# Masks of the third and fourth query tile added on VectorE instead of TensorE

**Profile.** The page is one execution under the profiler, slowest core; times in us unless marked ns, Lnnn a source line. Parts: engine busy times, 40 slices in busy tenths (PEclk is TensorE's granted clock), DMA queues, the critical chain, the costliest instruction groups (busy, mean ns, idle before and its releaser), DMA issues.

```text
span 402.8 us, 11549 instructions
## 1 busy us (share of the span) xinstructions
PE 389.5 (97%) x4318; PEld 301.2 (75%) x4318; DVE 327.0 (81%) x751; ACT 288.4 (72%) x557; POOL 305.9 (76%) x298
## 2 busy tenths in 40 slices
PE   7899999999999999999999999999899999999992
PEld 6666777777777777777777777777688888888882
DVE  2798898888789898788989788988839768788774
ACT  2598888888888788897888889898854444444440
POOL 2278768877776879997689998889896528778684
PEclk9999999999999999999999999999999999999997
DMA  8829977899988999998798886898997222333430
GB/s 183 236 40 173 182 134 132 156 166 144 175 149 132 149 165 159 151 170 133 134 173 163 166 156 133 154 183 174 194 186 188 80 81 82 87 118 86 118 93 26
DMA packets 178710, 57.43 MB, mean 143 GB/s; under 512 B 167040, under 2 KB 174208, under 8 KB 178464
## 3 DMA queue, kind: packets, MB, share of 16 engines
q1 hardware_dynamic: 178512, 56.12, 73.2%
q10 hardware_dynamic: 144, 0.59, 0.6%
HBM read 13.64 MB, written 1.11 MB: 37 GB/s over the span
## 4 chain that ended last, share of the span: by engine, by line
PE 83%; ACT 6%; DVE 3%; issue 3%; POOL 2%; DMA 2%; SPq 0%; DVEq 0%; POOLq 0%; ACTq 0%
PE ps_m L362 21%; PE ps_s L1164 17%; PE ps_s L362 15%; PE ps_z L362 5%; PE ps_y L1194 5%; PE ps_y L1196 4%; PE ps_y L1195 4%; PE ps_m L1204 4%; ACT p L687 3%; PE ps_s L1172 3%; DMA k_raw<-in_L_attn_K_dram 2%; DVE top_raw L887 2%; ACT ph L702 1%; ACT v L676 1%; POOL ph L509 0%
## 5 line engine op out<-in xcount | busy, mean ns | idle before, releaser
L509 POOL TENSOR_TENSOR ph<-p,ph 128x896 f16<-128x896 f32 x64 | 121.5, 1898 | 21.8 <-ACT ph L702 16.6
L687 ACT ACTIVATE p<-ps_s,top 128x128 f32<-128x128 f32 (+3 forms) x256 | 117.3, 531 | 13.9 <-DVE top L892 13.7
L887 DVE TENSOR_REDUCE top_raw<-ps_s 128x2 f32<-128x256 f32 (+3 forms) x128 | 102.1, 818 | 27.3 <-PE ps_s L1172 27.1
L1164 PE MATMUL ps_s<-kt,qt 64*128 64x128 f32 (+3 forms) x768 | 86.8, 345 | 0.7 <-ACT p L687 0.7
L790 ACT ACTIVATE qt<-ps_s 128x512 fp32r<-128x512 f32 x64 | 38.3, 598 | 52.1 <-PE ps_s L362 52.0
L1164 PEld LDWEIGHTS ps_s<-kt,qt 64*128 64x128 f32 x768 | 54.7, 185 | 27.3 <-issue 11.7
L1194 PEld LDWEIGHTS ps_y<-v,p_t 128*128 128x128 f16 x640 | 57.3, 97 | 10.3 <-issue 7.4
L1194 PE MATMUL ps_y<-v,p_t 128*128 128x66 f16 x640 | 64.7, 195 | 0.0
L1195 PE MATMUL ps_y<-v,p_t 128*128 128x64 f16 x640 | 64.1, 192 | 0.0
L1196 PE MATMUL ps_y<-v,p_t 128*128 128x66 f16 x640 | 64.0, 193 | 0.0
L1020 DVE SCALAR_TENSOR_TENSOR kt<-ps_s,qt 128x512 fp32r<-128x512 f32 x64 | 43.9, 686 | 17.9 <-ACT qt L790 16.3
(11 more groups left out here) (181 smaller groups left out, 759.5 us busy)
## 6 DMA issues: line engine op xcount, KB each, us to landing
c_row<-c_rows SPq DMA_DIRECT2D x32, 256.0 KB, 3.3
x<-in_L_attn_x_dram SPq DMA_DIRECT2D x4, 256.0 KB, 6.1
p_t<-ph SPq DMA_TRANSPOSE x64, 5.5
w_first<-in_L_ffn_W_dram SPq DMA_DIRECT2D x6, 128.0 KB, 4.2
out_dram<-x SPq DMA_DIRECT2D x3, 256.0 KB, 2.5
q_raw<-in_L_attn_Q_dram ACTq DMA_DIRECT2D x1, 512.0 KB, 5.6
k_raw<-in_L_attn_K_dram SPq DMA_DIRECT2D x1, 512.0 KB, 7.5
v_raw<-in_L_attn_V_dram SPq DMA_DIRECT2D x1, 512.0 KB, 5.1
```

Of the source, the lines that this page charges most:

```text
L509: pool.tensor_tensor(ph[:, n % 2, h, 1, cols], p[:, n % 2, h, cols], ph[:, n % 2, h, 0, cols], ALU.subtract).then_inc(lo_23, 1)
L687: nc.scalar.activation(p[:, n % 2, h, Q_AT[q]:Q_AT[q] + w], ps_s[:, (3 * n + k) % 2, h, S_AT[q]:S_AT[q] + w], ACT.Exp, bias=top[:, n % 2, ...
L887: nc.vector.tensor_reduce(top_raw[:, n % 2, q, :, 0], ps_s[:, (3 * n + k) % 2, :, S_AT[q]:S_AT[q] + w], AX.X, ALU.max, negate=True).then_i ...
L1164: nc.tensor.matmul(banks[h][:, S_AT[q]:S_AT[q] + w], qt[rows[h], n % 2, a, q * P:w], kt[rows[h], n % 2, c, 0:w], start=i == 0 and q == PIE ...
```

**Starting point.**

| | us |
|---|---|
| time before, median of 3 (404.61 to 404.71) | 404.61 |
| profiled execution, its own time | 404.62 |
| its span in the trace | 402.8 |
| PE busy | 389.5 (97%) |
| PEld busy | 301.2 (75%) |
| DVE busy | 327.0 (81%) |
| ACT busy | 288.4 (72%) |
| POOL busy | 305.9 (76%) |

**Task.**

```python
q = jnp.einsum('qdh,bcd->bhcq', Q, x) * sq
k = jnp.einsum('qdh,bcd->bhcq', K, x) * sq
v = jnp.einsum('vdh,bcd->bhcv', V, x) * sv
att = jnp.einsum('bhcq,bhCq->bhcC', q, k) / d_query
T = x.shape[1]
causal = jnp.arange(T)[:, None] >= jnp.arange(T)[None, :]
att = jnp.where(causal, att, -jnp.inf)
p = jax.nn.softmax(att, axis=-1)
y = jnp.einsum('bhcC,bhCv->bhcv', p, v)
z = jnp.einsum('dvh,bhcv->bcd', W, y) * (math.sqrt(d_embed / d_value) / num_heads)
...
x = _layernorm(x + _L0_attn_ref(x, L0_attn_Q, L0_attn_K, L0_attn_V, L0_attn_W), axis=-1)
x = _layernorm(x + _L0_ffn_ref(x, L0_ffn_Wg, L0_ffn_W1, L0_ffn_W2), axis=-1)
```

**Change tried.** The mask matmuls of tiles 2 and 3 are taken out; those of tiles 0 and 1 stay. For tiles 2 and 3 DVE runs one instruction for each head that adds a mask of zeros and -1e30 from SBUF to the scores in the bank, negates, writes the result into `p`, and takes the minimum of each row. ACT then takes the exponential from `p` in place, with scale -1. The bank is given back to PE by the DVE instruction, no longer by the exponential. The mask takes 512 columns of SBUF, for which `col` moves into `res`.

```diff
+    DVE_MASKED = (1, 2)
...
-        col = sb("col", [P, T], F32)
+        mask = sb("mask", [P, T], F32)
...
+        col = res[:, :, :].rearrange("p t d -> p (t d)")
...
+        def raw_at(n, k):
+            counts = [2 * len(PIECE[i]) if i in DVE_MASKED else len(PIECE[i]) for i in range(3)]
+            return n * sum(counts) + sum(counts[:k + 1])
...
                         for h in range(2):
-                            nc.scalar.activation(p[:, n % 2, h, Q_AT[q]:Q_AT[q] + w],
-                                                 ps_s[:, (3 * n + k) % 2, h, S_AT[q]:S_AT[q] + w], ACT.Exp,
-                                                 bias=top[:, n % 2, q, h:h + 1]).then_inc(exp_done, 1)
+                            dst = p[:, n % 2, h, Q_AT[q]:Q_AT[q] + w]
+                            src, scale = ps_s[:, (3 * n + k) % 2, h, S_AT[q]:S_AT[q] + w], 1.0
+                            if k in DVE_MASKED:
+                                src, scale = dst, -1.0
+                            nc.scalar.activation(dst, src, ACT.Exp, bias=top[:, n % 2, q, h:h + 1],
+                                                 scale=scale).then_inc(exp_done, 1)
...
                     if b > 0:
-                        act.wait_ge(m_filled, filled_at(("z", b - 1)))
-                    nc.scalar.activation(col[:, :], ps_z[:, :], ACT.Copy).then_inc(col_done, 1)
+                        act.wait_ge(x_norm, QT * b)
+                    nc.scalar.activation(col, ps_z[:, :], ACT.Copy).then_inc(col_done, 1)
...
                     if n >= 2:
                         dve.wait_ge(exp_done, 8 * n - 8)
+                    if n >= 2 and k in DVE_MASKED:
+                        dve.wait_ge(lo_23, 2 * n - 2)
                     for q in PIECE[k]:
                         w = (q + 1) * P
-                        nc.vector.tensor_reduce(top_raw[:, n % 2, q, :, 0],
-                                                ps_s[:, (3 * n + k) % 2, :, S_AT[q]:S_AT[q] + w], AX.X, ALU.max,
-                                                negate=True).then_inc(max_raw, 1)
+                        src = ps_s[:, (3 * n + k) % 2, :, S_AT[q]:S_AT[q] + w]
+                        if k in DVE_MASKED:
+                            for h in range(2):
+                                nc.vector.tensor_tensor_reduce(
+                                    p[:, n % 2, h, Q_AT[q]:Q_AT[q] + w], src[:, h, :], mask[:, T - w:], -1.0, 3e38,
+                                    ALU.add, ALU.min, top_raw[:, n % 2, q, h, 0:1]).then_inc(max_raw, 1)
+                        else:
+                            nc.vector.tensor_reduce(top_raw[:, n % 2, q, :, 0], src, AX.X, ALU.max,
+                                                    negate=True).then_inc(max_raw, 1)
...
-                    if g >= 2:
-                        pe.wait_ge(exp_done, {0: 8 * n - 2, 1: 8 * n, 2: 8 * n + 4}[k])
+                    n2, k2 = (g - 2) // 3, (g - 2) % 3
+                    if g >= 2 and k2 in DVE_MASKED:
+                        pe.wait_ge(max_raw, raw_at(n2, k2))
+                    elif g >= 2:
+                        pe.wait_ge(exp_done, 8 * n2 + (4, 6, 8)[k2])
...
-                    for q in PIECE[k]:
+                    for q in PIECE[k] if k not in DVE_MASKED else ():
```

More of the change, by code:

```diff
@@ L460, in _ @@
                                    pattern=[[-1, P]], channel_multiplier=1).then_inc(const_step, 1)
-                pool.memset(col[:, 0:P], 0.0).then_inc(const_step, 1)
+                pool.memset(mask[:, :], 0.0).then_inc(const_step, 1)
                 pool.memset(half_b[:, :, 0:2 * DQ], 0.0).then_inc(const_step, 1)
@@ L465, in _ @@
                 pool.wait_ge(const_step, 6)
-                pool.affine_select(out=col[:, 0:P], in_=col[:, 0:P], compare_op=ALU.is_ge, fill=MASKED, base=0,
+                pool.affine_select(out=mask[:, T - P:], in_=mask[:, T - P:], compare_op=ALU.is_ge, fill=MASKED, base=0,
                                    pattern=[[-1, P]], channel_multiplier=1).then_inc(const_step, 1)
@@ L470, in _ @@
                     pool.tensor_copy(half_b[r, 0, DQ:2 * DQ], ident[r, r]).then_inc(const_step, 1)
-                    pool.tensor_copy(half_b[r, 1, DQ:2 * DQ], col[r, r]).then_inc(const_step, 1)
+                    pool.tensor_copy(half_b[r, 1, DQ:2 * DQ], mask[r, T - P + r.start:T - P + r.stop]).then_inc(const_step, 1)
                     pool.wait_ge(const_step, 9 + 2 * half)
@@ L884, in maxima @@
                         dve.wait_ge(exp_done, 8 * n - 8)
+                    if n >= 2 and k in DVE_MASKED:
+                        dve.wait_ge(lo_23, 2 * n - 2)
                     for q in PIECE[k]:
                         w = (q + 1) * P
-                        nc.vector.tensor_reduce(top_raw[:, n % 2, q, :, 0],
-                                                ps_s[:, (3 * n + k) % 2, :, S_AT[q]:S_AT[q] + w], AX.X, ALU.max,
-                                                negate=True).then_inc(max_raw, 1)
+                        src = ps_s[:, (3 * n + k) % 2, :, S_AT[q]:S_AT[q] + w]
[7 more added lines that the diff above has]
+                                                    negate=True).then_inc(max_raw, 1)
                     tiles = slice(PIECE[k][0], PIECE[k][-1] + 1)
-                    dve.wait_ge(max_raw, 4 * n + PIECE[k][-1] + 1)
+                    dve.wait_ge(max_raw, raw_at(n, k))
                     nc.vector.tensor_reduce(top[:, n % 2, tiles, :], top_raw[:, n % 2, tiles, :, :], AX.X,
@@ L1163, in scores @@
                             for h in range(2):
-                                nc.tensor.matmul(banks[h][:, S_AT[q]:S_AT[q] + w], qt[rows[h], n % 2, a, q * P:w],
+                                ins = nc.tensor.matmul(banks[h][:, S_AT[q]:S_AT[q] + w], qt[rows[h], n % 2, a, q * P:w],
                                                  kt[rows[h], n % 2, c, 0:w], start=i == 0 and q == PIECE[k][0],
-                                                 stop=False, skip_group_check=k == 0)
-                    for q in PIECE[k]:
+                                                 stop=i == 2 and k in DVE_MASKED, skip_group_check=k == 0)
+                    for q in PIECE[k] if k not in DVE_MASKED else ():
                         end = S_AT[q] + (q + 1) * P
@@ L1222, in turn_out @@
                         pe.wait_ge(col_done, b + 1)
-                        src = col[:, :]
+                        src = col
                     else:
```

**Outcome.** Run time stayed within half a per cent, down by 0.3%.

The changed kernel took 403.33 us (median of 6 runs, 402.78 to 404.15) against 404.62 us before (6 runs, 404.50 to 404.80): a ratio of 0.997, 95% interval 0.9958 to 0.9981. It is faster, by 1.3 us where 3.5 were forecast and 6.4 us of mask matmuls (32 x 0.20) were taken out. The profiled execution has a span of 401.4 us against 402.8.

The account below looks back on a forecast made before the run. PE was taken to bound the attention slots; 6.4 us of its work goes, but VectorE becomes the limit at 8.34 us a slot against 8.45, leaving 0.11 us a slot, about 3.5 us: 401.0 us, between 397.5 and 408.0.

Parts of the forecast that it names:

- PE's saving: Attention slots on PE: taking out the mask matmuls of tiles 2 and 3 saves 0.20 us a slot, 6.4 us in all.
- VectorE's cost: Masked adds of tiles 2 and 3: 0.15 us more a slot, plus 0.05 us an instruction for row minima, 0.35 in all.
- The gap of 0.36 us: PE before the next slot's scores: the gap is PE's own, leaving VectorE up to 0.28 us of slack.
- The forecast 8.34 us a slot: VectorE's need in an attention slot: 8.45 - 0.18 - 0.28 + 0.35 us, above PE's 8.25, so VectorE becomes the limit.
- The step that failed: All 32 attention slots: 0.11 us a slot is left as gain, about 3.5 us in all.
- Exponentials from SBUF: ACT's exponentials of tiles 2 and 3: reading SBUF instead of the bank costs about the same.
- The way to the other side: VectorE's four masked adds: the minimum makes each 0.15 us longer, about 8.75 us a slot and 414 us; no separate chance.

**Why the prediction was right on the side and wrong on the size.**

The main cause of the outcome: taking the mask matmuls of tiles 2 and 3 off PE gives the full 0.2 us back only in slots that PE sets (a slot is the attention of one pair of heads). Those were thirteen of the 31 measured, 2.7 us together. The other eighteen lost 0.8 us on balance: ten slots with extra work on VectorE and ScalarE lost 0.4, because these engines are on the path there and the change makes their work longer (with PE's masks kept they lost 0.75); three slots in which PE or ScalarE waited for transposed probabilities lost 0.7; five early ones gained 0.3. With the masks merely left out on PE and VectorE as it was, the kernel took 400.45 us, 4.1 less than before; with VectorE's masks added and PE's kept, it took 406.13, 1.6 more. Together they made 403.33, 1.3 less than before (the two parts add up to 2.5, which their intervals do not tell apart from 1.3).

- PE's saving: 0.20 us a slot, from two pieces of the chain of 0.10 us each. Right. A plain slot, one without extra work, went from 8.46 to 8.25 us.
- VectorE's cost: 0.15 us a slot for the wider instructions, right to the hundredth (1.33 and 1.06 us against 1.26 and 0.98), and 0.20 us more for four row minima, wrong. The read of the minimum took 83 ns but ran beside the next instruction, so it was free.
- The gap of 0.36 us ahead of the next scores is PE's own and gives VectorE slack. Right for plain slots: with the VectorE masks alone they stayed at 8.45 to 8.46 us, and with the whole change they took 8.25, as with the masks merely left out on PE, so VectorE did not set them. The forecast 8.34 us a slot should have been 8.25.
- The step that failed: one slot, read around 150 us, was multiplied by 32 (0.11 us each, 3.5 in all). Two errors hid in it. The gain of a plain slot was put too low (0.11 us, measured 0.21), and slots of another kind were counted as equal. The slots in which x, value bounds, layer norm or the experts' weights add work to ScalarE and VectorE lost 0.4 us together instead: slot 27 went from 8.89 to 9.05 us, slot 29 from 8.29 to 8.47, and slots 12, 13, 14, 20, 21, 22 moved by less than 0.1. With the masks left out on PE alone, slots 13 and 21 kept 8.99 us against 9.00: PE was not their limit before either, although PE counts as busy for 39.94 of the 40 us around slot 13. The two errors worked against each other: with the plain slot right, the same sum would have given all of the 6.4 us, further off than 3.5.
- The transposes were left out of the sum. Behind a quicker PE the value products came before their probabilities: waits of PE's weight loads for the transposes rose from 0.8 to 3.4 us. With GpSimd's subtraction cut from 896 to 384 columns they were gone, and the change was worth 2.4 us (402.21 against 404.63) instead of 1.3. About 0.6 us of the 1.1 shows in the two slots whose value products had waited (16 and 26); 0.5 is slot 3, where a transpose that the cut does not reach was in time in that profile, perhaps by chance.
- Exponentials from SBUF were put at about the same cost. They took 717 against 684 ns for 512 columns and 606 against 578 for 384: 0.12 us a slot on ScalarE. In slot 27 the time runs round ScalarE and VectorE, from one exponential of tile 3 to the next, and 0.07 of it counts there. The Trainium skill, "VectorE: DVE Perf Modes", section "The TRN2 errata — SBUF-src ops pay a fixed extra latency per instruction", gives ScalarE 224 fixed cycles from SBUF and 172 from PSUM at 1.2 GHz. An estimate worked out from that page is 43 ns more an instruction; the trace has 33 and 28, the same way and somewhat less.
- The way to the other side, a row minimum that makes each instruction 0.15 us longer, did not come about.

VectorE is the limit of slot 21: with its low part of the values cut from 0.74 to 0.28 us, the slot fell from 9.00 to 8.73 us in the kernel before, with all of PE's masks in place. That the same holds for slot 13, which has the same work, is likely but not shown. In slot 27 that cut gave nothing, because there it lies ahead of a wait for ScalarE.

Left open: how much of what the loaded slots lose is ScalarE's longer exponential and how much VectorE's longer add (slot 27 has both on its path, and no run changed one alone), and what holds the loaded slots that no run singled out.

**What to carry to other kernels.**

Before a gain per iteration is multiplied by the number of iterations, list the iterations' lengths in the trace: those that differ have another limit, and each kind needs its own sum. Where one engine hands work to another that has room on the average, look at the iterations that carry extra work, since there the receiver is on the path. And a saving on the bounding engine is worth no more than the slack of the data that it waits for next: a transpose that landed in time by a little before lands too late after.

**What was not expected of the hardware.**

On VectorE a masked add with a row minimum cost no more than an add alone: 684 ns for 512 columns against 681 ns for the plain subtraction of the keys' low part, with an 83 ns read of the result running beside the next instruction. And the gaps ahead of PE's weight loads, where the scores change to other products, did not go away with the mask matmuls that stood there; they moved to what comes next (11.1 us of gaps ahead of the mask matmuls before; ahead of the value products 6.9 us before and 14.1 after, ahead of the transposes of y 6.5 after).
